# Attention scores on 32-row groups of the array in place of keys on a block diagonal: a small ViT tower on one core

## The chip, the cores and the metric

The kernel runs on 1 core of one Trainium2 chip. The time is device time in microseconds (us) of one execution, from several runs; lower is better. The profile is one more execution, taken with the hardware profiler. Engines: PE (TensorE), DVE (VectorE), ACT (ScalarE), POOL (GpSimd), SP (SyncE, which issues transfers here).

## The reference

A tower of two layers over 32 images of 37 tokens (36 patches and one class token) with 256 channels: patch embedding, a recurrent token mixer, a mixture of 8 experts, a differential attention, and a mixture of 32 experts with a shared one. The change touches the attention alone:

```python
H = 8
D = 32
scaling = D ** (-0.5)
q = (x @ Wq).reshape(B, T, 2 * H, D).transpose(0, 2, 1, 3) * scaling
kv = x @ Wkv
k, v = jnp.split(kv, 2, axis=-1)
k = k.reshape(B, T, 2 * H, D).transpose(0, 2, 1, 3)
v = v.reshape(B, T, H, 2 * D).transpose(0, 2, 1, 3)
dots = jnp.einsum('bhqd,bhkd->bhqk', q, k)
attn_w = jax.nn.softmax(dots.astype(jnp.float32), axis=-1).astype(dots.dtype)
...
attn_w = attn_w.reshape(B, H, 2, T, T)
attn_w = attn_w[:, :, 0] - lam * attn_w[:, :, 1]
attn = jnp.einsum('bhqk,bhkd->bhqd', attn_w, v)
rms = jnp.sqrt(jnp.mean(attn * attn, axis=-1, keepdims=True))
attn = gamma * (attn / (rms + EPS))
```

So each image has 16 score matrices ("components", two to a head) of 37 x 37, each a product over 32 channels.

## The kernel before, in words

One core does everything, stage after stage, with a barrier of all engines between stages. The attention has three: `phase_qkv` (norm and projections, which leave q and k as [128 channels, 4 blocks, tokens] and v by tokens, and set some buffers to zero on POOL), `phase_pairs` (scores, softmax, weighted sum), and the output projection, which is the start of the next stage.

`phase_pairs` works on 16 pairs of images (PAIRS = 16). SEQ is 37, the tokens of an image; QP is 64, the rows that an image's queries take of the 128 of a PSUM tile; GT is 74, the tokens of a pair; HD is 32, the channels of a component; G is 4, the components in a block of 128 channels. All buffers named with `[b]` are double, and b alternates with the pair t. Per pair:

- ACT `place_q` copies the queries into `q_pad` (L1808), 128 x 8 x 37, where each image's 37 queries stand in 64 columns, the others zero. ACT (L1810) and DVE `place_k` (L1842) copy the keys into `k_diag`: in a block of 4 components the keys of component g stand in rows 32g to 32g+31 and in their own 37 columns, and the rest is zero. DVE copies the row groups 0 to 2, in three instructions of 32 x 8 x 37, ACT the last one.
- PE `scores` (L1773): 8 products (2 images x 4 blocks), each over all 128 rows with 64 weight columns and 4 x 37 = 148 moving columns. Since the keys are block-diagonal, each component gets its own scores. The image chooses the half of the array's columns (`tile_position=(0, QP * img)`) and of the PSUM partitions. The result `score[b]` is two PSUM banks, and there are two such buffers.
- DVE `less_top`: the maximum over the 37 keys (L1848), and the scores less it (L1851), which frees the score buffer.
- ACT `exponentials` (L1815).
- DVE `denominators`: the sum (L1856), its reciprocal (L1858), the factor for every second component (L1861).
- POOL `combine`: the exponentials times the factors (L1882), and first plus second component of each head (two instructions of L1889), into `wts`.
- PE `turn` (L1783): 8 products that transpose the weights, ACT `copy_turned` (L1820), PE `weigh_v` (L1791): 8 products with v, ACT `copy_o` (a copy, L1825, and squares, L1828), DVE `mean_squares` (L1865).

The order on each engine is written out by `sweep`: in step s an engine does its parts one after another, each for pair s less a lag of its own. It has 21 steps on PE; the first and the last are peeled, and the middle is a loop of two steps per round. PE does scores of pair s-1, turn of s-4, weigh_v of s-5. DVE does place_k of s, less_top of s-2, denominators of s-3, mean_squares of s-6. ACT does place_q of s, exponentials of s-2, copy_turned of s-4, copy_o of s-5. POOL does combine of s-3. Between engines there are only semaphores. `scores` waits for k_placed, q_placed and topped (the maxima are taken off, so the score buffer is free); the placing waits for the scores of two pairs ago, whose buffers it overwrites.

Of the kernel before, what the change touches and what calls it, by code (L numbers as in the profile page):

```python
# [17 lines left out]
ALU = mybir.AluOpType  # L18
# [3 lines left out]
P = 128  # L22
# [22 lines left out]
QP = 64  # L45
# [1571 lines left out]
def phase_qkv(nc, c):  # L1617
# [3 lines left out]
    with ExitStack() as ctx:  # L1621
# [13 lines left out]
        with nc.Block() as block:  # L1635
# [73 lines left out]

            @block.gpsimd  # L1710
            def _(pool):
                for t in c.k_diag + c.q_pad + c.wts:
                    pool.memset(t[:], 0.0).then_inc(zeroed, 1)
                pool.wait_ge(zeroed, 6)


def sweep(eng, stages):
# [21 lines left out]
def phase_pairs(nc, c):  # L1739
# [5 lines left out]
    with ExitStack() as ctx:  # L1745
# [6 lines left out]
        wT = [sb("wT0", [GT, HEADS, GT]), c.spare[0:GT, 0:HEADS * GT].rearrange("p (h t) -> p h t", t=GT)]  # L1752

        o_sq = [c.w_o[0:GT, :, :].rearrange("p k n -> p (k n)"), c.gates[0:GT, 0:512]]
        score = [pb(f"score{b}", [P, 2, 512]) for b in range(2)]
        turned_w = pb("turned_w", [GT, 2, 512])
        o_ps = [pb(f"o{b}", [GT, 512]) for b in range(2)]
        k_placed, q_placed, scored, maxed, topped, exp_done = sem("k_placed"), sem("q_placed"), sem("scored"), sem("maxed"), sem("topped"), sem("exp_done")
        den_steps, den_done, scaled, combined = sem("den_steps"), sem("den_done"), sem("scaled"), sem("combined")
        turned, wT_done, o_out, squared, ms_done = sem("turned"), sem("wT_done"), sem("o_out"), sem("squared"), sem("ms_done")  # L1760
        by_bank = lambda ap: ap.rearrange("p (a c) t -> p a c t", a=2)
        of_pair = lambda x, rows, t: x[rows, :, bass.ds(t * 2 * SEQ, 2 * SEQ)].rearrange("p m (b t) -> p m b t", b=2)

        with nc.Block() as block:
            @block.tensor
            def _(pe):
                def scores(t, b):
                    pe.wait_ge(k_placed, t + 1)
                    pe.wait_ge(q_placed, t + 1)
                    pe.wait_ge(topped, t + 1)  # L1770
                    for img in range(2):
                        for m in range(G):
                            last = pe.matmul(score[b][QP * img:QP * img + QP, m // 2, (m % 2) * G * SEQ:(m % 2 + 1) * G * SEQ],  # L1773
                                             c.q_pad[b][:, m, img, :],
                                             c.k_diag[b][:, m, img, :, :].rearrange("p g t -> p (g t)"),
                                             start=True, stop=True, tile_position=(0, QP * img))
                    last.then_inc(scored, 1)

                def turn(t, b):
                    pe.wait_ge(combined, t + 3)  # L1780
                    pe.wait_ge(wT_done, t + 1)
                    for h in range(HEADS):
                        last = pe.matmul(turned_w[:, h // 4, (h % 4) * GT:(h % 4 + 1) * GT], c.wts[b][:, h, :],  # L1783
                                         c.pair_ident[:, :], start=True, stop=True)
                    last.then_inc(turned, 1)

                def weigh_v(t, b):
                    pe.wait_ge(wT_done, t + 2)
                    pe.wait_ge(squared, t + 1)
                    for h in range(HEADS):  # L1790
                        last = pe.matmul(o_ps[b][:, h * 64:(h + 1) * 64], wT[b][:, h, :],  # L1791
                                         c.v[:, t, h * 64:(h + 1) * 64] if isinstance(t, int) else
                                         c.v[:, bass.ds(t, 1), h * 64:(h + 1) * 64].rearrange("p o d -> p (o d)"),
                                         start=True, stop=True)
                    last.then_inc(o_out, 1)

                sweep(pe, [(1, scores), (4, turn), (5, weigh_v)])

            @block.scalar
            def _(act):  # L1800
# [4 lines left out]
                def place_q(t, b):  # L1805

                    wait_alone(c, act, scored, t + 1)
                    act.activation(c.q_pad[b][:, :, :, 0:SEQ], of_pair(c.q, slice(0, P), t), ACT.Copy)  # L1808
                    rows = slice(P - HD, P)
                    act.activation(c.k_diag[b][rows, :, :, G - 1, :], of_pair(c.k, rows, t), ACT.Copy).then_inc(q_placed, 1)  # L1810

                def exponentials(t, b):
                    act.wait_ge(topped, t + 3)
                    act.wait_ge(combined, t + 1)
                    act.activation(ex[b][:, :, :], dif[b][:, :, :], ACT.Exp, scale=HD ** -0.5).then_inc(exp_done, 1)  # L1815

# [14 lines left out]

            @block.vector
            def _(dve):
                dve.sem_inc(topped, 2)
                dve.sem_inc(ms_done, 2)

                def place_k(t, b):

                    wait_alone(c, dve, scored, t + 1)
                    for g in range(G - 1):  # L1840
                        rows = slice(HD * g, HD * g + HD)
                        last = dve.tensor_copy(c.k_diag[b][rows, :, :, g, :], of_pair(c.k, rows, t))  # L1842
                    last.then_inc(k_placed, 1)

                def less_top(t, b):
                    dve.wait_ge(scored, t + 3)
                    sc = score[b][:, :, 0:2 * G * SEQ].rearrange("p a (c t) -> p a c t", t=SEQ)
                    dve.tensor_reduce(top[b][:, :].rearrange("p (a c) -> p a c", a=2), sc, AX.X, ALU.max).then_inc(maxed, 1)  # L1848
                    dve.wait_ge(maxed, t + 1)
                    dve.wait_ge(exp_done, t + 1)  # L1850
                    dve.tensor_tensor(by_bank(dif[b][:, :, :]), sc,  # L1851
                                      by_bank(top[b][:, :].unsqueeze(2).to_broadcast([P, COMPS, SEQ])), ALU.subtract).then_inc(topped, 1)
# [13 lines left out]
                                      c.o_ms[:, bass.ds(t, 1), :].rearrange("p o h -> p (o h)"),  # L1866
                                      o_sq[b][:, :].rearrange("p (h d) -> p h d", d=64), AX.X, ALU.add).then_inc(ms_done, 1)

                sweep(dve, [(0, place_k), (2, less_top), (3, denominators), (6, mean_squares)])

            @block.gpsimd
            def _(pool):
# [23 lines left out]
def tower(nc, dram):  # L1896
    with ExitStack() as ctx:
# [60 lines left out]
        with ExitStack() as attention:  # L1958
# [8 lines left out]
            with ExitStack() as heads:  # L1967
                hb = lambda name, shape: heads.enter_context(nc.sbuf_tensor(f"at_{name}", shape, F32))
                c.q, c.k, c.v = hb("q", [P, 4, TOK]), hb("k", [P, 4, TOK]), hb("v", [GT, PAIRS, 512])

                diag, pad = 4 * 2 * 4 * SEQ, 4 * 2 * QP
                placed = [c.raw_all[:, b * (diag + pad):(b + 1) * (diag + pad)] for b in range(2)]
                c.k_diag = [x[:, 0:diag].rearrange("p (m b g t) -> p m b g t", m=4, b=2, g=4) for x in placed]
                c.q_pad = [x[:, diag:diag + pad].rearrange("p (m b t) -> p m b t", m=4, b=2) for x in placed]
                c.spare = c.raw_all[:, 2 * (diag + pad):2 * RAW]
                c.wts = [hb(f"wts{b}", [P, HEADS, GT]) for b in range(2)]
                phase(phase_qkv)
                phase(phase_pairs)
# [85 lines left out]
```

## Time and profile before

| what | value |
| --- | --- |
| time, median of 3 runs | 1182.86 us |
| lowest and highest | 1178.73 and 1185.69 us |
| time of the profiled execution | 1186.35 us |
| its span | 1184.6 us |
| phase_pairs in it | 660 to 757 us |

The profile gives one execution. A fp32 product leaves two records in it on PE, each with a weight load on PEld; the counts of its rows are counts of records. The placing writes `raw` in the rows (q_pad and k_diag lie in that buffer), `y` holds the differences and exponentials.

### The profile page before, as it was taken

What the parts mean: (1) busy time and instruction counts of PE and PEld (TensorE: products, weight loads), DVE (VectorE), ACT (ScalarE), POOL (GpSimd) and SP (SyncE); (2) the same over time, 40 slices, a digit from 0 to 9 for tenths busy, and PEclk for the clock granted to TensorE, in tenths of its full rate; (3) what the DMA queues carried; (4) which work ended last, traced back from release to release, by engine and by line L of the source; (5) the groups of instructions that cost most, each with busy time, mean ns of one, the idle gap of its engine ahead of it and who ended that gap; (6) DMA issues with size and microseconds to landing.
All of it is one profiled execution on the core that took longest, in us unless ns stands there. A gap on an engine that the chain in (4) does not pass through costs nothing. (4 is left out here: it accounts for less than half of the span.)

```text
span 1184.6 us, 15969 instructions
## 1 busy us (share of the span) xinstructions
PE 1019.3 (86%) x6027; PEld 900.9 (76%) x6027; DVE 657.3 (55%) x963; ACT 276.8 (23%) x456; POOL 355.5 (30%) x267
## 2 busy tenths in 40 slices
PE   8999576767795999999699678597599999999997
PEld 6756455555574999999587567586599999999997
DVE  1733699999657112111130699714567676767664
ACT  0332000000111211111043455311232333233321
POOL 0034544444202354544200144503113132323220
PEclk9789799998875999999789898778699999999999
DMA  8000100000006999998300000100332324242411
GB/s 290 6 1 1 36 1 0 1 0 1 24 1 237 341 328 326 331 324 271 62 1 1 1 1 0 55 1 1 115 107 96 122 80 135 68 135 67 135 41 41
DMA packets 23046, 111.99 MB, mean 95 GB/s; under 512 B 4534, under 2 KB 12406, under 8 KB 17112
## 3 DMA queue, kind: packets, MB, share of 16 engines
q0 software_dynamic: 8880, 62.40, 15.5%
q1 hardware_dynamic: 14120, 48.96, 12.3%
q8 instruction: 32, 0.52, 0.2%
q14 instruction: 14, 0.11, 0.0%
HBM read 103.81 MB, written 7.53 MB: 94 GB/s over the span
## 5 line engine op out<-in xcount | busy, mean ns | idle before, releaser
L573 PE MATMUL py<-rs,red 128*128 128x296 f32 x256 | 88.6, 474 | 52.3 <-POOL rs L648 43.4
L623 DVE TENSOR_TENSOR_SCAN state<-w,kv 128x592 f32<-128x592 f32 x64 | 123.1, 1925 | 0.0
L1479 PE MATMUL moe_pu<-hi,moe_whi 128*128 128x392 f32 (+1 forms) x408 | 107.5, 345 | 4.7 <-DVE moe_wlo L1537 4.7
L648 POOL TENSOR_TENSOR rs<-state,r 128x576 f32<-128x576 f32 x64 | 79.4, 1242 | 98.4 <-PE py L573 67.3
L1479 PE MATMUL moe_pu<-hi,moe_wlo 128*128 128x392 f32 (+1 forms) x408 | 107.1, 344 | 0.0
L1479 PE MATMUL moe_pu<-lo,moe_whi 128*128 128x392 f32 (+1 forms) x408 | 107.0, 344 | 0.0
L573 PEld LDWEIGHTS py<-rs,red 128*128 128x128 f32 x256 | 48.7, 210 | 75.2 <-POOL rs L648 56.0
L1302 DVE TENSOR_SCALAR moe_yb<-moe_ps,row_gates 128x256 f32<-128x256 f32 x26 | 12.6, 483 | 160.7 <-PE moe_ps L1225 160.7
L1213 PE MATMUL moe_ps<-moe_xt,moe_wt_area 128*128 128x128 f32 x832 | 99.0, 278 | 0.0
L1213 PEld LDWEIGHTS moe_ps<-moe_xt,moe_wt_area 128*128 128x128 f32 x832 | 97.0, 195 | 0.1
L1225 PE MATMUL moe_ps<-moe_wt_area,moe_hid 128*128 128x256 f32 x416 | 93.9, 379 | 0.0
L1445 POOL CAST moe_whi<-raw 128x1536 fp32r<-128x1536 f32 x16 | 23.5, 1469 | 232.2 <-PE moe_pd L1492 212.2
L1559 DVE TENSOR_TENSOR moe_hlo<-moe_hid,moe_hhi 128x784 fp32r<-128x784 f32 (+1 forms) x51 | 65.2, 1279 | 47.4 <-ACT moe_hhi L1529 47.4
L1553 DVE TENSOR_TENSOR moe_act_out<-moe_pu,moe_act_out 128x392 f32<-128x392 f32 (+1 forms) x102 | 57.4, 564 | 53.3 <-PE moe_pu L1479 52.9
L1225 PEld LDWEIGHTS moe_ps<-moe_wt_area,moe_hid 128*128 128x128 f32 x416 | 77.1, 190 | 9.4
L1479 PEld LDWEIGHTS moe_pu<-hi,moe_whi 128*128 128x128 f32 x408 | 75.7, 190 | 5.0 <-DVE moe_wlo L1537 5.0
L1479 PEld LDWEIGHTS moe_pu<-hi,moe_wlo 128*128 128x128 f32 x408 | 75.8, 190 | 0.0
L1479 PEld LDWEIGHTS moe_pu<-lo,moe_whi 128*128 128x128 f32 x408 | 75.7, 189 | 0.0
L1527 ACT ACTIVATE moe_act_out<-moe_pu 128x392 f32<-128x392 f32 (+1 forms) x102 | 50.8, 500 | 98.6 <-PE moe_pu L1479 98.4
L1529 ACT ACTIVATE moe_hhi<-moe_hid 128x784 fp32r<-128x784 f32 (+1 forms) x51 | 44.0, 863 | 127.7 <-DVE moe_hid L1557 127.7
L1447 POOL TENSOR_TENSOR moe_wlo<-raw,moe_whi 128x1536 fp32r<-128x1536 f32 x16 | 65.5, 4093 | 1.3
L1352 ACT ACTIVATE moe_hid<-moe_ps 128x512 f32<-128x512 f32 x52 | 31.1, 597 | 146.7 <-PE moe_ps L1213 146.6
(306 smaller groups left out, 1922.7 us busy)
## 6 DMA issues: line engine op xcount, KB each, us to landing
moe_spread<-gate_rows SPq DMA_DIRECT2D x17, 1184.0 KB, 6.5
raw<-in_moe SPq DMA_DIRECT2D x17, 768.0 KB, 7.7
x_rows<-raw SPq DMA_DIRECT2D x5, 256.0 KB, 2.2
moe_wt_area<-sums SPq DMA_DIRECT2D x5, 256.0 KB, 5.1
red<-in_red SPq DMA_DIRECT2D x1, 1024.0 KB, 10.0
sel_r<-in_sel POOLq DMA_DIRECT2D x1, 1024.0 KB, 5.4
raw<-in_wqkv SPq DMA_DIRECT2D x1, 1024.0 KB, 5.3
r<-in_patches SPq DMA_DIRECT2D x2, 432.0 KB, 4.9
```

The costliest lines, as they stand in the source:

```text
L573: last = pe.matmul(py[:, q, 0:CH], c.red[:, j, :], rs[j % SLOTS][:, q * CH:(q + 1) * CH], start=(j == 0), stop=(j == HS - 1))
L623: dve.tensor_tensor_scan(state[j % SLOTS][:, :], span(c.w, i), kv[j % SLOTS][:, :], 0.0, op0=ALU.mult, op1=ALU.add).then_inc(scanned, 1)
L648: pool.tensor_tensor(im(rs[j % SLOTS])[:, :, 1:SEQ], im(state[j % SLOTS])[:, :, 0:SEQ - 1], rv[:, :, 1:SEQ], ALU.mult).then_inc(rs_ready, 1)
L1213: last = pe.matmul(pu[b % 2][j // 4][:, j % 4, :], up_at(wt[b % WB], k, j), xt[b % 2][:, k, :], start=(k == 0), stop=(k == KH - 1))
L1225: last = pe.matmul(pd[b % 2][:, 0:C], hid[b % 2][:, j, :], down_at(wt[b % WB], j), start=(j == 0), stop=(j == UP - 1))
L1352: act.activation(hid[b % 2][:, 4 * q:4 * q + 4, :], pu[b % 2][q][:, :, :], ACT.Silu).then_inc(hid_ready, 1)
L1447: pool.tensor_tensor(wlo[b][:, :], raw[b][:, 0:WIDTH], whi[b][:, :].bitcast(F32), ALU.subtract).then_inc(split_done, 1)
L1479: last = pe.matmul(pu[j][:, 0:w], up_at(wt[b], k, j), xt[:, k, at], start=(n == 0), stop=(n == 5))
L1527: act.activation(o[:, j, 0:w], pu[bank][:, 0:w], ACT.Silu).then_inc(act_done, 1)
L1529: act.activation(hhi[q][:, :, 0:w], hid[q][:, :, 0:w], ACT.Copy).then_inc(hi_ready, 1)
L1553: dve.tensor_tensor(act_out[q][:, a, 0:w], pu[2 * a + 1][:, 0:w], act_out[q][:, a, 0:w], ALU.mult).then_inc(multiplied, 1)
L1559: dve.tensor_tensor(hlo[q][:, :, 0:w], hid[q][:, :, 0:w], hhi[q][:, :, 0:w].bitcast(F32), ALU.subtract).then_inc(hid_split, 1)
```

## The change

The keys are no longer placed on a block diagonal. ACT copies the keys of the pair as they are, all 128 rows in one instruction, into `k_now`; `place_k` on DVE is gone, with its semaphore. `scores` issues 32 products per pair in place of 8: for each block m, image and component g one product over the 32 rows of that component, with 64 weight columns and 37 moving columns, at `tile_position=(HD * g, QP * img)`. The row group g writes PSUM bank g, so the scores of a pair take four banks, and with 8 banks in all there is one score buffer where there were two: `scores` of a pair waits until DVE has taken the maxima off the pair before it. DVE reads the four banks in an order that keeps the components where they were. `phase_qkv` sets only q_pad and wts to zero.

```diff
-                for t in c.k_diag + c.q_pad + c.wts:
+                for t in c.q_pad + c.wts:
                     pool.memset(t[:], 0.0).then_inc(zeroed, 1)
-                pool.wait_ge(zeroed, 6)
+                pool.wait_ge(zeroed, 4)
...
-        score = [pb(f"score{b}", [P, 2, 512]) for b in range(2)]
+        score = pb("score", [P, G, 512])
...
-        by_bank = lambda ap: ap.rearrange("p (a c) t -> p a c t", a=2)
+        by_bank = lambda ap: ap.rearrange("p (m g) t -> p m g t", g=G)
...
                 def scores(t, b):
-                    pe.wait_ge(k_placed, t + 1)
                     pe.wait_ge(q_placed, t + 1)
                     pe.wait_ge(topped, t + 1)
-                    for img in range(2):
-                        for m in range(G):
-                            last = pe.matmul(score[b][QP * img:QP * img + QP, m // 2, (m % 2) * G * SEQ:(m % 2 + 1) * G * SEQ],
-                                             c.q_pad[b][:, m, img, :],
-                                             c.k_diag[b][:, m, img, :, :].rearrange("p g t -> p (g t)"),
-                                             start=True, stop=True, tile_position=(0, QP * img))
+                    for m in range(4):
+                        for img in range(2):
+                            for g in range(G):
+                                rows = slice(HD * g, HD * g + HD)
+                                last = pe.matmul(score[QP * img:QP * img + QP, g, m * SEQ:(m + 1) * SEQ],
+                                                 c.q_pad[b][rows, m, img, :], c.k_now[b][rows, m, img, :],
+                                                 start=True, stop=True, tile_position=(HD * g, QP * img))
                     last.then_inc(scored, 1)
...
                     act.activation(c.q_pad[b][:, :, :, 0:SEQ], of_pair(c.q, slice(0, P), t), ACT.Copy)
-                    rows = slice(P - HD, P)
-                    act.activation(c.k_diag[b][rows, :, :, G - 1, :], of_pair(c.k, rows, t), ACT.Copy).then_inc(q_placed, 1)
+                    act.activation(c.k_now[b][:, :, :, :], of_pair(c.k, slice(0, P), t), ACT.Copy).then_inc(q_placed, 1)
 
                 def exponentials(t, b):
-                    act.wait_ge(topped, t + 3)
+                    act.wait_ge(topped, t + 2)
...
-                dve.sem_inc(topped, 2)
+                dve.sem_inc(topped, 1)
...
-                def place_k(t, b):
-
-                    wait_alone(c, dve, scored, t + 1)
-                    for g in range(G - 1):
-                        rows = slice(HD * g, HD * g + HD)
-                        last = dve.tensor_copy(c.k_diag[b][rows, :, :, g, :], of_pair(c.k, rows, t))
-                    last.then_inc(k_placed, 1)
...
-                    sc = score[b][:, :, 0:2 * G * SEQ].rearrange("p a (c t) -> p a c t", t=SEQ)
-                    dve.tensor_reduce(top[b][:, :].rearrange("p (a c) -> p a c", a=2), sc, AX.X, ALU.max).then_inc(maxed, 1)
+                    sc = score[:, :, 0:4 * SEQ].rearrange("p g (m t) -> p m g t", t=SEQ)
+                    dve.tensor_reduce(top[b][:, :].rearrange("p (m g) -> p m g", g=G), sc, AX.X, ALU.max).then_inc(maxed, 1)
...
-                sweep(dve, [(0, place_k), (2, less_top), (3, denominators), (6, mean_squares)])
+                sweep(dve, [(2, less_top), (3, denominators), (6, mean_squares)])
```

On PE, where the loop of `phase_pairs` begins (one row is one kind of instruction with its output, input and count):

```order
 L1732 UNCONDITIONAL_BRANCH
 L1732 ISA
-L1773 MATMUL pr_score<-raw 64x148 x8
+L1774 MATMUL pr_score<-raw 64x37 x32
 L1780 REGISTER_ALU
 L1781 REGISTER_ALU
```

The place of scores in the step is the same; 32 instructions stand there in place of 8, and turn and weigh_v stay behind them.

On DVE, the second step of the loop of `phase_pairs`, before:

```order
L1842 COPY raw<-at_k 32x8x37
L1842 ISA
L1842 COPY raw<-at_k 32x8x37
L1842 ISA
L1842 COPY raw<-at_k 32x8x37
L1848 TENSOR_REDUCE pr_top<-pr_score 128x16
L1851 TENSOR_TENSOR y<-pr_score,pr_top 128x592
L1856 TENSOR_REDUCE pr_den<-y 128x16
L1857 ISA
L1858 RECIPROCAL pr_den<-pr_den 128x16
L1859 REGISTER_ALU
L1861 TENSOR_SCALAR pr_den<-pr_den,neg_lam 128x8
```

and the same step with the change:

```order
L1837 REGISTER_ALU
L1839 TENSOR_REDUCE pr_top<-pr_score 128x16
L1842 TENSOR_TENSOR y<-pr_score,pr_top 128x592
L1847 TENSOR_REDUCE pr_den<-y 128x16
L1848 ISA
L1849 RECIPROCAL pr_den<-pr_den 128x16
L1850 REGISTER_ALU
L1852 TENSOR_SCALAR pr_den<-pr_den,neg_lam 128x8
```

The three copies are gone from the head of the step (L1842 is the subtraction in the new numbering), and the maximum is its first work.

## Rows read from the trace of the kernel before

**Rows 1.** Busy time by engine, from the page

```profile
PE 1019.3 (86%) x6027; PEld 900.9 (76%) x6027; DVE 657.3 (55%) x963; ACT 276.8 (23%) x456; POOL 355.5 (30%) x267
```

**Rows 2.** Stretches: length, then each engine's busy us (instructions), granted clock, DMA

```profile
660.00:757.00 97.00, 70.66 (x768) 64.53 (x768) 84.22 (x144) 49.78 (x96) 41.14 (x48) 0.92 0.00 1
...
678.23:726.02 47.79, 33.85 (x405) 31.16 (x406) 45.35 (x73) 24.20 (x48) 20.88 (x25) 1.00 0.00 1
726.02:732.84 6.82, 6.82 (x46) 6.18 (x45) 6.44 (x12) 3.75 (x7) 2.57 (x3) 0.50 0.00 0
```

**Rows 3.** Timeline of one step: start us, us, engine, line, what [idle before it]

```profile
701.25 1.28 PE L1783 MATMUL pr_turned_w<-pair_ident,at_wts 128*74 128x74 f32 x16 [1.75 <-POOL at_wts L1889]
701.32 0.78 DVE L1848 TENSOR_REDUCE pr_top<-pr_score 128x16 f32<-128x592 f32 x1
702.13 0.77 DVE L1851 TENSOR_TENSOR y<-pr_score,pr_top 128x592 f32<-128x592 f32 x1
...
702.37 1.22 PE L1791 MATMUL pr_o<-at_v,pr_wT 74*74 x16
...
702.93 0.70 ACT L1815 ACTIVATE y<-y 128x592 f32<-128x592 f32 x1 [2.70 <-DVE y L1851]
...
703.52 1.78 PE L1773 MATMUL pr_score<-raw 128*64 128x148 f32 x16
703.54 0.64 ACT L1820 ACTIVATE raw<-pr_turned_w 74x592 f32<-74x592 f32 x1
...
704.04 0.68 DVE L1865 TENSOR_REDUCE o_ms<-gates 74x512 f32 x1
704.08 0.58 ACT L1825 ACTIVATE pair_area<-pr_o 74x512 f32 x1
704.27 1.18 POOL L1882 TENSOR_TENSOR y<-y,pr_den 128x592 f32<-128x592 f32 x1 [3.16 <-DVE pr_den L1861]
704.56 0.59 ACT L1828 ACTIVATE w_o<-pr_o 74x512 f32<-74x512 f32 x1
704.93 2.23 DVE L1842 COPY raw<-at_k 32x296 f32 x3 [0.21 <-issue]
705.04 0.46 ACT L1808 ACTIVATE raw<-at_q 128x296 f32 x1
705.50 0.45 ACT L1810 ACTIVATE raw<-at_k 32x296 f32 x1
705.53 1.45 POOL L1889 TENSOR_TENSOR at_wts<-y 64x296 f32<-64x296 f32 x2
...
707.11 1.28 PE L1783 MATMUL pr_turned_w<-pair_ident,at_wts 128*74 128x74 f32 x16 [1.81 <-POOL at_wts L1889]
707.18 0.77 DVE L1848 TENSOR_REDUCE pr_top<-pr_score 128x16 f32<-128x592 f32 x1
```

**Rows 4.** Single-column products in the stage before (timeline), and the stretch behind them

```profile
595.01 4.17 PE L131 MATMUL qkv_ps<-mean_w,pair_area 128*74 128x1 f32 x61
...
599.72:609.90 10.18, 8.63 (x29) 7.10 (x28) 7.79 (x15) 3.43 (x5) 0.00 (x0) 0.50 0.00 0
```

**Rows 5.** Short products elsewhere, timeline, PE

```profile
386.21 1.75 PE L1194 MATMUL moe_ps<-moe_weighed,moe_at_row 128*128 128x26 bf16 x60
```

**Rows 6.** Stretches inside one burst of scores, its own instructions: PE, PEld, clock

```profile
703.50:704.06 0.56, 0.54 (x4) 0.55 (x5) 1.00 0.00 0
704.06:704.50 0.44, 0.44 (x9) 0.44 (x8) 1.00 0.00 0
```

**Rows 7.** Timeline of PE where the granted clock is 0.50

```profile
727.55 3.28 PE L1773 MATMUL pr_score<-raw 128*64 128x148 f32 x16
...
734.01 1.28 PE L1773 MATMUL pr_score<-raw 128*64 128x148 f32 x12
```

**Rows 8.** POOL's memsets in phase_qkv, two of them of k_diag, by line

```profile
L1713 POOL MEMSET raw<- 128x1184 f32 (+1 forms) x4 | 3.0, 806 | 12.6 <-SPq L1635 12.6
```

More of the change, by code:

```diff
@@ L1754, in phase_pairs @@
         o_sq = [c.w_o[0:GT, :, :].rearrange("p k n -> p (k n)"), c.gates[0:GT, 0:512]]
-        score = [pb(f"score{b}", [P, 2, 512]) for b in range(2)]
+        score = pb("score", [P, G, 512])
         turned_w = pb("turned_w", [GT, 2, 512])
         o_ps = [pb(f"o{b}", [GT, 512]) for b in range(2)]
-        k_placed, q_placed, scored, maxed, topped, exp_done = sem("k_placed"), sem("q_placed"), sem("scored"), sem("maxed"), sem("topped"), sem("exp_done")
+        q_placed, scored, maxed, topped, exp_done = sem("q_placed"), sem("scored"), sem("maxed"), sem("topped"), sem("exp_done")
         den_steps, den_done, scaled, combined = sem("den_steps"), sem("den_done"), sem("scaled"), sem("combined")
         turned, wT_done, o_out, squared, ms_done = sem("turned"), sem("wT_done"), sem("o_out"), sem("squared"), sem("ms_done")
-        by_bank = lambda ap: ap.rearrange("p (a c) t -> p a c t", a=2)
+        by_bank = lambda ap: ap.rearrange("p (m g) t -> p m g t", g=G)
         of_pair = lambda x, rows, t: x[rows, :, bass.ds(t * 2 * SEQ, 2 * SEQ)].rearrange("p m (b t) -> p m b t", b=2)
@@ L1969, in tower @@
                 c.q, c.k, c.v = hb("q", [P, 4, TOK]), hb("k", [P, 4, TOK]), hb("v", [GT, PAIRS, 512])
[L1971 to L1975, printed above, removed]
+                pad, kept = 4 * 2 * QP, 4 * 2 * SEQ
+                placed = [c.raw_all[:, b * (pad + kept):(b + 1) * (pad + kept)] for b in range(2)]
+                c.q_pad = [x[:, 0:pad].rearrange("p (m b t) -> p m b t", m=4, b=2) for x in placed]
+                c.k_now = [x[:, pad:pad + kept].rearrange("p (m b t) -> p m b t", m=4, b=2) for x in placed]
+                c.spare = c.raw_all[:, 2 * (pad + kept):2 * RAW]
                 c.wts = [hb(f"wts{b}", [P, HEADS, GT]) for b in range(2)]
```

## The prediction

> **What bounds the kernel now.** I read the page's busy shares first: PE is the busiest engine of the whole program, DVE has 55% [rows 1]. That is an average over a dozen stages, and the change touches one of them, so the next view was the busy time by stretch. The stage that forms and applies the attention weights (phase_pairs) fills 660 to 757 us: DVE is busy 84.22 of 97.00 us, PE 70.66, ACT 49.78, POOL 41.14 [rows 2]. In its steady part, 678.23 to 726.02 us, DVE has 45.35 of 47.79 us, which is 95%, and PE 33.85 [rows 2]. The timeline of one step shows why [rows 3]: DVE starts its maximum at 701.32 and the next at 707.18, so a step is 5.86 us. It works without a gap from 701.32 to 704.72 (maximum, subtraction, sum, two small ones, mean squares: 3.40 us), and then spends 704.93 to 707.16 on three copies that put three of the four row groups of the keys on the block diagonal (2.23 us, with 0.21 us of issue ahead). PE meanwhile does the products turn and weigh_v, 701.25 to 703.52, then the scores to about 705.3, and stands idle until 707.11. The turn waits there for POOL, whose chain hangs on DVE's denominators. So DVE sets the step, and its copies are on the path.
>
> **What goes.** The three copies of each pair go: 2.23 + 0.21 = 2.4 us of DVE in each of the steps that have them all [rows 3]. What remains of DVE is 3.4 us, 3.5 with a wait between. ACT copies all 128 rows of the keys where it copied 32. The row of q, 128 partitions wide, took 0.46 us and that of k, 32 wide, 0.45 us [rows 3], both with 296 elements per partition: cost 0. ACT then has 0.70 + 0.64 + 0.58 + 0.59 + 0.46 + 0.46 = 3.43 us per step, 3.6 with its waits. POOL keeps 1.18 + 1.45 = 2.63 us. Two memsets on POOL go in the stage before [rows 8]: nothing waits for them there except POOL's own end of stage, and the stage still has its norm, at 595.01 [rows 4], and all its projections up to 660 us before it. Cost and gain 0; if that cover were gone, they would be 2 us. Maximum and subtraction read the same 592 elements per partition in another order (four banks of 148, not two of 296): 0.77 us each, unchanged.
>
> **What comes.** PE issues 32 score products per pair in place of 8. Each fp32 product leaves two records in the trace, with a weight load each: 64 in place of 16. The old 16, of 148 columns, took 1.78 us from first to last, of which the last product only lands in some 0.2 us (turn's 1.28 us overlap what follows them by 0.16): 1.6 us to issue [rows 3]. No row has a product on 32 rows beside another on other rows, so the new burst is bounded:
>
> - Dear end: one weight load after another. 64 records of a single moving column with 74 weight columns took 4.17 us for the 61 in the row, 68 ns each [rows 4]; these are paced by the weights alone. Scaled to 64 weight columns (an estimate) it is 58 ns. So 64 records take 3.7 us, 4.3 us unscaled.
> - Cheap end: the fastest rate of load and product in the trace, 60 in 1.75 us, 29 ns or a little less [rows 5]. That would be 1.7 to 1.9 us. If even that were beaten, the burst would no longer matter: ACT and DVE hold a step at 3.6 us.
> - Taken: 29 ns, 1.86 us. The old burst shows that products on two different column halves do run side by side: in its first 0.56 us four records are running or begin, in the next 0.44 us nine [rows 6]. The second half's products begin before the first half's last ones, although they stand behind them in the program, so PE looks a few records ahead. Ahead in the new order stands the next row group. I take two tiles at work at any time, each at 58 ns per record.
>
> The Trainium skill, page "TensorE: Matmul & The Clock Gate", Part 3, says that a weight load overlaps running products where the row group differs, and that products on different row groups start about 4 ns apart. Taken literally, the burst would be nearly free; that is rival B. No run shown here has different row groups at once, so the trace neither confirms nor denies it.
>
> A step on PE is then turn and weigh_v, 703.52 - 701.25 = 2.27 us, plus 1.86, plus 0.1 us for the handover from scores to turn (the one from weigh_v to scores is inside the 2.27): 4.2 us. This is more than ACT's 3.6 and DVE's 3.5, so **PE becomes the bound**.
>
> The scores have one buffer now, so scores(t+1) wait until DVE has finished with scores(t). The last product needs 0.2 us to land and DVE 0.1 + 1.6 us after it, 1.9 in all; behind scores on PE stand turn and weigh_v, 2.27 us of work that does not need the buffer. The wait is hidden, with some 0.4 us to spare. The other half of DVE's step (1.9 us) lies beside the next scores. In the first three steps, where PE has only scores to do, the cover is gone: the cycle is 1.9 + 0.2 + 1.7 = 3.8 us, where before it was copies and maximum, 2.2 + 1.6 = 3.8: no change. ACT's copies feed scores one step ahead, beside turn. The waits of turn for POOL end as well: the combination is done 2.8 us (DVE's part) + 0.2 + 2.63 = 5.6 us after its DVE step starts, and turn comes one step, the maximum with the subtraction and the scores after it, 4.2 + 1.6 + 1.9 = 7.7 us.
>
> **The sum.** Twelve of the 21 steps have all of it (steps 4 to 15): 12 x (5.86 - 4.2) = 20 us less. Against it stands the clock. At half clock a step of PE takes twice its 4.2 us, 8 us with rounding. One stretch of 6.82 us inside the steady part had the granted clock 0.50, level 1.2 GHz [rows 2], and a step of PE there went from 727.55 to 734.01, 6.5 us [rows 7], so DVE hid most of it. Uncovered, such a stretch costs 6.8 x (1 - 4.2/8) = 3.2 us, less the 0.6 already paid: 3 us. Sum: 17 us less. The profiled execution took 1186.35 us (span 1184.6), 3.5 above the median of 1182.86; 17 off it is 1169, and off the median 1166. A measurement of this kernel can tell about 0.5%, 6 us, from no change.
>
> **Rivals.**
> A, slower: **the row groups do not run side by side.** Then the change does not do what it says, and the scores are paced by 64 weight loads in a row. At 58 ns the step is 3.7 + 2.4 = 6.1 us, at 68 ns 6.7, against 5.86. That is 12 x 0.24 to 12 x 0.84 = 3 to 10 us more, and the first three steps pay another 1.9 to 2.5 us each, 6 to 7 us, since nothing covers the single buffer there; with the clock's 3 us it is 12 to 20 us, or 1195 to 1203. It decides from a burst of about 3.0 us on, 47 ns per record: there 12 x 0.5 = 6 us of gain meet 3 us in the first steps and 3 us of clock. For it: products of one tile keep 68 ns [rows 4], and both loads of a product are on the same tile. Against it: the column halves run together [rows 6], loads included. Chance 0.14.
> B, more: **all eight tiles run together**, the burst is 1 us or less, and the step is set by ACT or DVE at 3.6 us: 12 x 2.26 = 27 us less, the clock hidden again, 1156. For it: independent rows and banks; against: the look-ahead of a few records. Chance 0.17.
> C, less: **a short product costs more than its columns.** Should each record of 37 columns occupy its tile like one of some 60, the 64 of them hold the burst at 64 x 41 ns = 2.6 us (1.6 us x 60/37). The step is 5.0 us, 12 x 0.86 = 10 less, with 3 back for the clock and 2 for the first three steps: 5 less, 1178. For it: the records of one column took no less than 68 ns [rows 4]. The Trainium skill, "TensorEngine Tiling (Array Packing)", Instruction Overhead, speaks against the change in this way: a product with one free column takes as long as with 60, and tiling should not be taken from a dimension that is small. Chance 0.11.
> D, slower: **the clock.** Single-column products kept PE busy without a break from 595.01 to 599.2, and behind them the granted clock was 0.50 for 10 us [rows 4]. PE's old scores streamed 148 columns per load, the new ones 37. If the chip takes this for idleness, steps of 8 us replace those of 5.86; at 45% of the steps the gain is gone, with all of them it is 12 x 2.1 = 26 us more, 1209. Against it: turn and weigh_v stay, and PE's pauses shrink. Chance 0.08 for more than half the steps.
>
> **How the numbers follow.** The forecast, a burst of 1.7 to 2.3 us, has 0.50: 1166. Faster by over 0.5% are forecast, B, and a third of C: 0.71. The rest of C gives 0.08 for no change, as it lies less than 6 us off, and a little of D. A and most of D give 0.21 for slower. The range runs from B's 1156 over C to 1190, which takes in A between its deciding point and about 55 ns per record, and leaves out the rest of A and of D, under 0.2.
>
> **What would show it.** Right: no copy of at_k on DVE; DVE below 80% in the steady part; PE above 90%, turn without an idle time before it; the score burst from its first record to the first of turn 1.8 to 2.1 us; maxima 4.2 us apart. A shows as a burst over 3.4 us, B as one near 1 us and ACT without waits, C as about 41 ns per record, D as the granted clock of 0.50 over most of the stage. I am wrong altogether if DVE still sets the step, waiting for scores that wait for it, with PE idle between.

## The result, and the profile after

The changed kernel takes 1154.3 us (median of 4 runs); the kernel before, run beside it, 1183.7. The ratio is 0.974, with a 95% interval of 0.969 to 0.978: 31 us less (29 by the medians). That is faster, as forecast, by nearly twice what was forecast, and below the low end of the range (1156). The ratio leaves out one slow run of the changed kernel, the profiled one of 1166.5 us, and takes in a fifth of 1147.6.

The excess of the profiled execution lies ahead of the stage that was changed: its stage starts at 670.40 us, where a second profile of the same kernel (e8) has 662.18, and its granted clock was 0.83 in the first 132 us, where that of e8 was 0.90. It is read here inside phase_pairs only. That stage ran from 670.40 us (ACT's first copy) to 736.94 (DVE's last mean squares), 66.5 us, where the kernel before took from 659.95 to 756.68, 96.7. The 30.2 us of difference are about the whole result.

The busy times by stretch, the stage and its steady part (answering [rows 2]: length, PE, PEld, DVE, ACT, POOL busy, granted clock):

```profile
670.00:737.00 67.00, 53.47 (x1536) 50.61 (x1536) 53.07 (x96) 48.22 (x96) 41.18 (x48) 0.88 0.01 2
...
686.00:722.00 36.00, 33.15 (x1020) 31.50 (x1018) 33.50 (x62) 30.59 (x63) 26.52 (x32) 1.00 0.00 1
```

DVE has lost 31 us of work in the stage (84.22 to 53.07) and is still the busiest in the steady part, 33.50 of 36.00 us, 93%; PE is at 92% and ACT at 85%. The timeline of one step (answering [rows 3]):

```profile
699.26 0.69 ACT L1814 ACTIVATE y<-y 128x592 f32<-128x592 f32 x1
699.45 0.76 DVE L1839 TENSOR_REDUCE pr_top<-pr_score 128x16 f32<-128x592 f32 x1
...
700.24 0.77 DVE L1842 TENSOR_TENSOR y<-pr_score,pr_top 128x592 f32<-128x592 f32 x1
...
701.16 0.86 PE L1774 MATMUL pr_score<-raw 32*64 32x37 f32 x64 [0.19 <-DVE y L1842]
...
701.95 1.29 PE L1783 MATMUL pr_turned_w<-pair_ident,at_wts 128*74 128x74 f32 x16
...
702.32 0.68 DVE L1856 TENSOR_REDUCE o_ms<-w_o 74x512 f32 x1
702.32 1.18 POOL L1873 TENSOR_TENSOR y<-y,pr_den 128x592 f32<-128x592 f32 x1 [0.55 <-DVE pr_den L1852]
702.42 0.44 ACT L1809 ACTIVATE raw<-at_k 128x296 f32 x1
...
702.92 0.76 DVE L1839 TENSOR_REDUCE pr_top<-pr_score 128x16 f32<-128x592 f32 x1
```

From maximum to maximum it is 702.92 - 699.45 = 3.47 us; the steps are shorter and longer in turn, 3.30 to 3.50 us. DVE goes straight from the mean squares to the next maximum. The new number is the burst of scores: 64 records from 701.16 to the first of turn at 701.95, 0.79 us, or 12.3 ns a record. I had put it at 1.86 us. PE waits 0.19 us for DVE's subtraction before it: the single buffer, seen at work.

Where the 30.2 us come from can be read off the first, the fourth and the fourteenth maximum. Before:

```profile
665.36 0.77 DVE L1848 TENSOR_REDUCE pr_top<-pr_score 128x16 f32<-128x592 f32 x1
...
677.99 0.77 DVE L1848 TENSOR_REDUCE pr_top<-pr_score 128x16 f32<-128x592 f32 x1
...
736.32 0.78 DVE L1848 TENSOR_REDUCE pr_top<-pr_score 128x16 f32<-128x592 f32 x1
```

and with the change:

```profile
672.48 0.78 DVE L1839 TENSOR_REDUCE pr_top<-pr_score 128x16 f32<-128x592 f32 x1 [3.46 <-PE pr_score L1774]
...
681.34 0.78 DVE L1839 TENSOR_REDUCE pr_top<-pr_score 128x16 f32<-128x592 f32 x1
...
716.52 0.76 DVE L1839 TENSOR_REDUCE pr_top<-pr_score 128x16 f32<-128x592 f32 x1
```

From the stage's start to the first maximum it was 5.4 us and is 2.1, 3.3 less. The next three steps took 12.6 us and take 8.9, 3.8 less. The ten after them took 58.3 us and take 35.2, 23.2 less. What follows is the same (20.4 us both times).

At the start of the stage the granted clock was 0.50 for 17 us (from 668.66 to 685.73), and there a burst takes 1.2 us:

```profile
677.16 1.19 PE L1774 MATMUL pr_score<-raw 32*64 32x37 f32 x64 [1.77 <-DVE y L1842]
680.11 1.18 PE L1774 MATMUL pr_score<-raw 32*64 32x37 f32 x64 [1.77 <-DVE y L1842]
```

### The profile page after: what moved, and what is told of

It reads as the page before. It is cut to its first block and busy times, and to the rows that moved or that the text cites. A ratio compares the mean times of both kernels' runs of the same rounds, so it can differ in the third digit from the quotient of the medians.

```text
span 1164.8 us, 17414 instructions
## 1 busy us (share of the span) xinstructions
PE 1009.8 (87%) x6795; PEld 890.6 (76%) x6795; DVE 629.3 (54%) x915; ACT 275.2 (24%) x456; POOL 353.9 (30%) x265
## 5 line engine op out<-in xcount | busy, mean ns | idle before, releaser
L573 PE MATMUL py<-rs,red 128*128 128x296 f32 x256 | 85.7, 461 | 54.2 <-POOL rs L648 45.3
L623 DVE TENSOR_TENSOR_SCAN state<-w,kv 128x592 f32<-128x592 f32 x64 | 125.9, 1969 | 0.0
L1302 DVE TENSOR_SCALAR moe_yb<-moe_ps,row_gates 128x256 f32<-128x256 f32 x26 | 12.6, 484 | 161.0 <-PE moe_ps L1225 161.0
```

Of the source, the lines that this page charges most:

```text
L573: last = pe.matmul(py[:, q, 0:CH], c.red[:, j, :], rs[j % SLOTS][:, q * CH:(q + 1) * CH], start=(j == 0), stop=(j == HS - 1))
L623: dve.tensor_tensor_scan(state[j % SLOTS][:, :], span(c.w, i), kv[j % SLOTS][:, :], 0.0, op0=ALU.mult, op1=ALU.add).then_inc(scanned, 1)
```

## The experiments

The question after the result was why the burst is so short, and which part of the change earned what. A tile here is one row group of 32 rows in one column half of the array; the changed kernel uses eight of them. Four kernels first, against 1186.2 us of the kernel before.

**e1, column halves alternate.** One row group for 16 records in a row:

```diff
-                    for m in range(4):
-                        for img in range(2):
-                            for g in range(G):
+                    for g in range(G):
+                        for m in range(4):
+                            for img in range(2):
```

> The changed kernel with its 32 score products in another order: row group outermost, then block, then image, so that neighbours in the program differ only in the column half and 16 records in a row use one row group. Theory 1 (tiles near each other in the program run side by side, each at about 58 ns per record): two tiles at work, 29 ns per record, a burst of 1.9 us, a step of 4.2 us on PE; 12 x (4.2 - 3.45) = 9 us more than the changed kernel, so some 20 us under the kernel before. Rival 2 (a record on 32 rows is cheap by itself, whatever its neighbours): the burst stays at 0.8 us and the time at the changed kernel's 1154 us.

**e2, row groups alternate.** The same lines as `for img`, `for m`, `for g`:

```diff
-                    for m in range(4):
-                        for img in range(2):
+                    for img in range(2):
+                        for m in range(4):
                             for g in range(G):
```

> The same with the image outermost, then block, then component: four row groups in turn, one column half for 32 records. Theory 1: four tiles at work, 58 / 4 = 15 ns per record, a burst of 0.95 to 1.0 us; a step of DVE's 3.4 us still covers it, so within 3 us of the changed kernel. Rival 2: 0.8 us and no change either. Rival 3 (it is the column halves that overlap, as in the kernel before, and row groups do not): 58 ns per record, a burst of 3.7 us, a step of 6.1 us, a time above the kernel before.

**e3, one tile at a time.** `for g`, `for img`, `for m`:

```diff
-                    for m in range(4):
-                        for img in range(2):
-                            for g in range(G):
+                    for g in range(G):
+                        for img in range(2):
+                            for m in range(4):
```

> The same with component outermost, then image, then block: eight records in a row on one tile before the next tile's. Theory 1: 58 ns per record, less where a tile's last records overlap the next one's first; a burst of 3.0 to 3.7 us, a step of 5.4 to 6.1 us; 0 to 12 us over the kernel before. Rival 2: burst 0.8 us and 1154 us. If it is near 2.6 us (41 ns), short products on one tile cost their 60 columns.

Measured: e1 had 1165.2, 1166.8, 1193.2 and 1200.5 us in four runs, too far apart for a ratio; e2 1154.3 us, ratio 0.975 (0.971 to 0.978); e3 1218.1 us, ratio 1.029 (1.024 to 1.034), slower than the kernel before. The same 32 products, the same work on every other engine, and 64 us between two orders.

Timelines of PE, e1:

```profile
697.49 1.29 PE L1783 MATMUL pr_turned_w<-pair_ident,at_wts 128*74 128x74 f32 x16
...
699.86 1.46 PE L1774 MATMUL pr_score<-raw 32*64 32x37 f32 x64
701.25 1.29 PE L1783 MATMUL pr_turned_w<-pair_ident,at_wts 128*74 128x74 f32 x16
```

e2:

```profile
697.61 1.01 PE L1774 MATMUL pr_score<-raw 32*64 32x37 f32 x64 [0.27 <-DVE y L1842]
698.55 1.29 PE L1783 MATMUL pr_turned_w<-pair_ident,at_wts 128*74 128x74 f32 x16
```

e3, from one burst to the next, and the first 100 us of its stage as a stretch (the whole stage is 136.4 us long, with a mean granted clock of 0.53):

```profile
706.39 4.24 PE L1774 MATMUL pr_score<-raw 32*64 32x37 f32 x64
710.56 2.30 PE L1783 MATMUL pr_turned_w<-pair_ident,at_wts 128*74 128x74 f32 x16
712.66 2.22 PE L1791 MATMUL pr_o<-at_v,raw 74*74 x16
714.81 4.24 PE L1774 MATMUL pr_score<-raw 32*64 32x37 f32 x64
```

```profile
656.80:756.20 99.40, 94.07 (x1132) 91.95 (x1133) 39.51 (x70) 31.67 (x64) 28.79 (x34) 0.50 0.00 1
```

Bursts from first record to first of turn: e1 1.39 us, 21.7 ns a record; e2 0.94 us, 14.7 ns; the changed kernel's 12.3 ns; all at full clock. So the order counts, and rival 2 falls. Row groups run side by side without any alternation of column halves (e2), and rival 3 falls. Theory 1 has e2 to the nanosecond (15), but its unit is wrong, since e1 has 21.7 where it said 29: that e2 came out is luck. In e1 the step is then 701.25 - 697.49 = 3.76 us (turn to turn), set by PE as the sum of its parts: 1.39 + 2.27 + 0.1.

e3 shows something else besides. Its burst of 4.17 us is 65 ns a record, but at the granted clock 0.50, level 1.2 GHz, at which PE stayed for 99.4 us on end although it was busy for 94.07 of them. Turn and weigh_v take nearly twice their time too, and 8.42 us per step make it the slowest kernel here. One burst of e3 fell into a short stretch at full clock:

```profile
756.20:759.60 3.40, 3.40 (x79) 3.29 (x79) 1.21 (x2) 2.34 (x5) 2.00 (x3) 1.00 0.00 0
```

```profile
756.57 2.47 PE L1774 MATMUL pr_score<-raw 32*64 32x37 f32 x64
758.97 1.78 PE L1783 MATMUL pr_turned_w<-pair_ident,at_wts 128*74 128x74 f32 x16
```

It took 758.97 - 756.57 = 2.40 us, 37.5 ns a record.

e1's profile, of the 1165 us run, had 0.50 for the first 30.7 us of the stage and 1.00 from then on. Its two long runs had a lower clock over the whole execution (0.886 and 0.881, against 0.910 in the other two), so the low clock lasted longer in them; that this was in phase_pairs is likely but not shown, as they have no profile.

**e4, the kernel before without DVE's copies.** Keys of row groups 0 to 2 are left out, so its scores are not right.

```diff
-                    pe.wait_ge(k_placed, t + 1)
...
-                sweep(dve, [(0, place_k), (2, less_top), (3, denominators), (6, mean_squares)])
+                sweep(dve, [(2, less_top), (3, denominators), (6, mean_squares)])
```

> The kernel before, with its 8 products of 148 columns and two score buffers, but without DVE's three copies per pair: keys of row groups 0 to 2 are not placed, so their scores are zero. Theory 1 (the copies set the step, and then the burst of 1.6 us does): a step of 1.6 + 2.27 + 0.1 = 4.0 us on PE, 12 x 1.86 = 22 us under the kernel before, 1161 us. Rival 4 (the shorter burst gives nothing, DVE's copies are all of it): a step of 3.45 us and all of the change's 30 us.

Measured 1163.7 us, ratio 0.983 (0.977 to 0.989): 20 us less, within 13 to 27. Its stage is 72.3 us long in the profile (660.49 to 732.81), 24.4 less than before. The step, scores to scores (timeline of PE):

```profile
697.14 1.78 PE L1772 MATMUL pr_score<-raw 128*64 128x148 f32 x16
...
701.13 1.78 PE L1772 MATMUL pr_score<-raw 128*64 128x148 f32 x16
```

3.99 us against 4.0 from the sum of PE's parts, and 20 to 24 us against 22. Theory 1 holds: without the copies PE's step of 1.6 us of scores and 2.4 of the rest sets the pace.

Four more, against 1187.4 us of the kernel before.

**e5, the short burst with DVE's copies.**

```diff
+                    for g in range(G - 1):
+                        rows = slice(HD * g, HD * g + HD)
+                        last = dve.tensor_copy(c.k_now[b][rows, :, :, :], of_pair(c.k, rows, t))
+                    last.then_inc(k_placed, 1)
...
-                    act.activation(c.k_now[b][:, :, :, :], of_pair(c.k, slice(0, P), t), ACT.Copy).then_inc(q_placed, 1)
+                    act.activation(c.k_now[b][P - HD:P, :, :, :], of_pair(c.k, slice(P - HD, P), t), ACT.Copy).then_inc(q_placed, 1)
```

> The changed kernel with DVE's three copies of 32 rows put back (into k_now as they are, ACT copies the last 32 rows): the short burst alone. Theory 1 (DVE sets the step before and after, and the short burst only matters once the copies are gone): a step of 3.4 + 2.4 = 5.8 us, the time of the kernel before, within 6 us; the single score buffer may cost a little more, since maximum and scores can't overlap. Rival (the burst is worth its 0.8 us per step by itself): 12 x 0.8 = 10 us under the kernel before.

Measured 1190.1 us, ratio 1.003 (0.999 to 1.006). The maxima stand 697.17 - 691.30 = 5.87 us apart, as before (timeline of DVE and PE):

```profile
691.30 0.78 DVE L1848 TENSOR_REDUCE pr_top<-pr_score 128x16 f32<-128x592 f32 x1
...
693.03 1.18 PE L1775 MATMUL pr_score<-raw 32*64 32x37 f32 x64 [1.25 <-DVE y L1851]
694.14 2.30 PE L1784 MATMUL pr_turned_w<-pair_ident,at_wts 128*74 128x74 f32 x16
696.24 2.22 PE L1792 MATMUL pr_o<-at_v,pr_wT 74*74 x16
...
697.17 0.78 DVE L1848 TENSOR_REDUCE pr_top<-pr_score 128x16 f32<-128x592 f32 x1
```

The burst of 1.18 us is one at half clock: over 670 to 740 us the mean granted clock of this profile was 0.57, with the same products in the same order as in the changed kernel. A whole step of PE took 5.4 us there (693.03 to 698.46), just under DVE's 5.8. DVE waited for PE's scores only 0.9 us in those 70 us, so the low clock isn't what holds the steps at 5.8 to 5.9. The profiled stage is longer than that of the kernel before by 5.5 us (102.3), 4.6 of them at its end, where the last pairs have no copies left and the clock was low for part of the time.

So the copies alone give 20 us, the short burst alone nothing, both 31: the burst is worth 11 us by the times, 6 by the stages in the profiles (72.3 to 66.5 us), and only once the copies are off DVE. The intervals of the times leave room for both figures.

**e6 and e7, full rows.** e1's and e3's order, with all 128 rows in each product (the four components of a block are summed):

```diff
-                                rows = slice(HD * g, HD * g + HD)
                                 last = pe.matmul(score[QP * img:QP * img + QP, g, m * SEQ:(m + 1) * SEQ],
-                                                 c.q_pad[b][rows, m, img, :], c.k_now[b][rows, m, img, :],
-                                                 start=True, stop=True, tile_position=(HD * g, QP * img))
+                                                 c.q_pad[b][:, m, img, :], c.k_now[b][:, m, img, :],
+                                                 start=True, stop=True, tile_position=(0, QP * img))
```

> The e1 kernel with each of its 32 products over all 128 rows in place of 32 (the four components of a block are then summed, so the scores are other numbers); 64 weight columns, 37 moving columns and the alternation of column halves stay. Theory 5 (a record is paced by what it streams, about 31 ns for 37 columns, and by its weight load only where 128 rows are loaded): 58 ns per record and tile, two tiles, 29 ns, a burst of 1.9 us and a step of 4.2 us. Rival 6 (rows don't matter, the load of 64 weight columns costs the same for 32 rows and 128): the burst of e1, 1.4 us, 22 ns per record.

> The e3 kernel (eight records in a row on one tile) over all 128 rows. e3 kept the granted clock at 0.50 for its whole stage with PE busy 95% of it. Theory 7 (the clock falls because little of the array works: 32 rows at a time): with 128 rows the clock stays at 1.00 for most of the stage, 58 ns per record, a burst of 3.7 us, a step of 6.1 us, 1190 to 1200 us. Rival 8 (it falls because few columns are streamed per load): half clock here too, a burst of 7 us, a step over 11 us, above 1260 us.

Measured: e6 1174.7 us, ratio 0.990 (0.987 to 0.994); e7 1178.0 us, ratio 0.993 (0.989 to 0.996). Timelines of PE, e6:

```profile
697.99 2.06 PE L1773 MATMUL pr_score<-raw 128*64 128x37 f32 x64
699.99 1.29 PE L1782 MATMUL pr_turned_w<-pair_ident,at_wts 128*74 128x74 f32 x16
```

and e7, with its last and longest stretch of one clock:

```profile
696.58 2.48 PE L1773 MATMUL pr_score<-raw 128*64 128x37 f32 x64
698.99 1.29 PE L1782 MATMUL pr_turned_w<-pair_ident,at_wts 128*74 128x74 f32 x16
```

```profile
680.40:752.10 71.70, 65.72 (x1288) 63.87 (x1286) 48.35 (x86) 43.56 (x84) 36.32 (x43) 1.00 0.00 1
```

e6 has 2.00 us, 31 ns a record, as theory 5 says in sum (29), against 21.7 for 32 rows: rows matter where two halves alternate, and rival 6 falls. But e7, eight on one tile, has 2.41 us, 37.7 ns, not 58. So my price of a weight load, scaled from 74 weight columns, was wrong by itself: a record with 64 weight columns and 128 rows needs at most 38 ns on one tile, and two tiles bring that to 31, not to half. e7's expected time, 1190 to 1200 us, was missed with it.

e3 and e7 can be compared directly. At full clock they have 37.5 and 37.7 ns. At 0.50, the first burst of the stage, e3 and then e7:

```profile
656.83 4.24 PE L1774 MATMUL pr_score<-raw 32*64 32x37 f32 x64 [5.25 <-ACT raw L1809]
```

```profile
660.01 4.24 PE L1773 MATMUL pr_score<-raw 128*64 128x37 f32 x64 [5.25 <-ACT raw L1808]
```

They are the same at either clock: one tile after another, 32 rows cost what 128 cost. What makes a record of 32 rows cheaper is other tiles at work beside it (e1 against e6). So at full clock e3's step would be that of e7, 4.7 us, and its time near 1178 us (an estimate from e7). That puts some 40 of e3's 64 us over the changed kernel down to the clock, and the rest to its order.

e7's clock was 1.00 in all but about 17 us at its start, with the order, the columns and the weight columns of e3; only the rows of a product differ. Rival 8 falls. The pair came out as theory 7 has it (all four runs of e3 took over 1215 us, all ten of e7 under 1185), but one pair of kernels does not show more than that.

**e8, the changed kernel once more.**

> The changed kernel as it is, for a second profile and time beside the others of this call: 1154 us within 4, a step of 3.4 us, the burst 0.82 us at full clock.

Measured 1154.9 us, ratio 0.973 (0.968 to 0.978); the stage from 662.18 to 728.30, 66.1 us.

**What holds the step now.** Four kernels on top of the changed one; the kernel before took 1184.5 us beside e9 and e10, and 1185.1 beside e11 and e12. e9 moves DVE's third small operation to POOL:

```diff
-                    dve.tensor_scalar(den[b][:, 1::2], den[b][:, 1::2], c.neg_lam[:, 0:1], None, ALU.mult).then_inc(den_done, 1)
...
+                    pool.tensor_scalar(den[b][:, 1::2], den[b][:, 1::2], c.neg_lam[:, 0:1], None, ALU.mult).then_inc(lam_done, 1)
```

> The changed kernel with DVE's third small operation per pair (the factor for every second component, 0.23 us and its waits) moved to POOL, ahead of its combination. The changed kernel's step is 3.4 to 3.5 us, with DVE at 3.40 and ACT at 3.41 us of work. Theory (DVE and ACT bound it together): DVE falls to 3.1 us, ACT holds the step at 3.4 us, the time stays within 2 us of the changed kernel. Rival (DVE alone sets the step): 3.2 us, 12 x 0.25 = 3 us less.

e10 leaves out ACT's copy of the keys as well, so all its scores are zero, and sets `k_now` to zero with two memsets on POOL in the stage before:

```diff
-                    act.activation(c.k_now[b][:, :, :, :], of_pair(c.k, slice(0, P), t), ACT.Copy).then_inc(q_placed, 1)
```

> e9 without ACT's copy of the keys as well (k_now stays zero, so all scores are zero; two memsets on POOL come back in the stage before). ACT has 2.97 us of work per step, DVE 3.1, POOL 2.9, PE 0.82 + 2.3 + 0.1 = 3.2. Theory (four engines within 0.3 us of each other): a step of 3.2 us, PE the bound, 12 x 0.2 = 2 to 3 us under the changed kernel. Rival (something else holds the step, such as the single score buffer): the step stays at 3.4 us.

Measured: e9 1154.8 us, ratio 0.976 (0.973 to 0.979); e10 1153.0 us, ratio 0.974 (0.972 to 0.976). Both as the changed kernel, and in both the maxima stay 3.43 us apart. For e9 that was expected, for e10 not: with work taken off DVE and ACT the step did not move, and my theory of four engines near each other failed there. The timeline of e10 shows, beside PE's wait for DVE, one that the steps of the changed kernel don't have:

```profile
696.84 0.86 PE L1774 MATMUL pr_score<-raw 32*64 32x37 f32 x64 [0.22 <-DVE y L1841]
...
697.97 0.68 DVE L1852 TENSOR_REDUCE o_ms<-w_o 74x512 f32 x1 [0.31 <-ACT w_o L1826]
```

DVE waits for ACT's squares, PE for DVE's subtraction. That makes a ring: subtraction, scores, turn and weigh_v, ACT's squares, mean squares, and the next maximum and subtraction. e11 (made from e9) and e12 (from e10) cut it by taking the mean squares a step later:

```diff
-                sweep(dve, [(2, less_top), (3, denominators), (6, mean_squares)])
+                sweep(dve, [(2, less_top), (3, denominators), (7, mean_squares)])
```

> e9 with DVE's mean squares taken one step later (lag 7 in place of 6). Both e9 and e10 kept the changed kernel's step of 3.43 us, although DVE and then ACT had less to do: DVE now waits 0.3 us for ACT's squares and PE 0.2 to 0.3 us for DVE's subtraction. Theory 9 (a ring over two steps holds them: subtraction, the next scores through the single buffer, turn, weigh_v, ACT's copy and squares, mean squares, maximum and subtraction; 6.8 us per two steps): a step later the ring is cut, and ACT's 3.41 us of work set the step: 3.4 us still, DVE with waits for scores in place of squares. Rival: 3.2 us.

> e10 (no copy of the keys on ACT, scores zero) with the mean squares one step later. Theory 9: with the ring cut and ACT at 2.97 us, PE sets the step, 0.82 + 2.3 + 0.1 = 3.2 us, and the maxima stand 3.2 us apart. Rival 10 (the step is held by something else, such as the buffer's own turn of subtraction, scores and maximum): 3.4 us as in e10.

Measured: e11 1156.2 us, ratio 0.973 (0.965 to 0.981); e12 1155.5 us, ratio 0.974 (0.968 to 0.981). The waits of DVE for squares and of PE for DVE are gone; the step of e12 is 3.15 and 3.12 us at first and then 3.36 on average. Timeline of e12:

```profile
701.92 1.28 PE L1783 MATMUL pr_turned_w<-pair_ident,at_wts 128*74 128x74 f32 x16 [0.25 <-POOL at_wts L1878]
...
702.02 0.31 POOL L1868 TENSOR_SCALAR pr_den<-pr_den,neg_lam 128x8 f32<-128x8 f32 x1 [0.23 <-POOL at_wts L1878]
...
705.41 0.31 POOL L1868 TENSOR_SCALAR pr_den<-pr_den,neg_lam 128x8 f32<-128x8 f32 x1 [0.28 <-POOL at_wts L1878]
```

So the ring was real, and behind it stands POOL: its four instructions are 2.94 us, but from one 0.31 us operation to the next it is 705.41 - 702.02 = 3.39 us, with 0.45 us of waits between its own instructions that my 2.9 left out. Neither theory 9's 3.2 nor rival 10's cause is what e12 shows, and no version beat the changed kernel by what can be measured.

One thing these four can't tell: all of them have the operation of 0.31 us on POOL, and with it POOL's own round of 3.39 us lies just under the 3.43 of e9 and e10. What the changed kernel, whose POOL has 2.63 us of work, would gain from less work on DVE or ACT alone was not tried.

## Why the prediction was wrong

**What held.** The copies were on the path, and their removal is worth what the sum of PE's parts gave for the old burst (e4: step 3.99 of 4.0 us). ACT's wider copy costs nothing (0.44 us for 128 rows against 0.45 for 32). Maximum and subtraction kept their 0.76 and 0.77 us. That the memsets cost nothing was not tried by itself; two memsets put back (e10 and e12) left the time where it was. The single buffer costs PE 0.19 us of waiting in the step shown (2.8 us over ten steps), beside DVE's work.

**The step that failed: the price of the new burst.** "I take two tiles at work at any time, each at 58 ns per record" gave 1.86 us; it is 0.79. Two errors stand in it. The unit, 58 ns, was scaled from products with 74 weight columns (68 ns); a record with 64 weight columns and 128 rows measures 37.7 ns even on one tile (e7), and one with 32 rows 37.5 (e3). And more tiles than two work at once: 21.7 ns with two column halves in turn, 14.7 with four row groups, 12.3 with all eight tiles. My "cheap end" of 29 ns, the fastest rate in the trace before, was no end: those 60 products all stood on the full width of the array.

From it followed the second error, "PE becomes the bound". With 0.79 us PE's step is 3.2 us, below DVE's 3.4, and DVE, which has no idle time in the steady steps, goes on at its own pace: 3.4 us and not 4.2. The sign that I gave for my being wrong altogether, DVE still setting the step, came in part: DVE sets it, but by its own work and not by waiting for scores. Another sign, "PE above 90%", came too (92%), although PE was not the bound. That DVE is not alone in it is what e9 shows: with 0.23 us less on DVE the step stayed, held by the ring and by POOL at nearly the same length.

The outcome is rival B (chance 0.17), whose sum was 27 us less, 1156; it had 12 steps of 5.86 us come down to 3.6. Ten steps were that long, and they came down to 3.5 on average, which is 23.2 us. The other 7.1 lie at the stage's start, where I had said "no change": the first maximum comes 3.3 us sooner, as it no longer stands behind DVE's copies for three pairs, and the next three steps took 2.5, 5.1 and 5.1 us, not the 3.8 that I had put for them, and take 3.0 each.

The rule that I cited beside rival B, that products on different row groups run nearly free of each other (the Trainium skill, "TensorE: Matmul & The Clock Gate", Part 3), is borne out in kind by e2 against e6 and e7. In size the whole burst is not the 4 ns per product that the Trainium skill has there: it is 64 records at 12.3 ns, 24.7 ns per fp32 product. By those 4 ns alone the 32 products would issue in some 0.13 us (an estimate from that page of the Trainium skill); the measurement decides. The rule against tiling a small dimension (the Trainium skill, "TensorEngine Tiling (Array Packing)", Instruction Overhead) would have made rival C right (2.6 us); the burst of 0.79 contradicts it for this shape.

**The rivals.** A asked for row groups that don't overlap; e2 excludes it. Its price (1195 to 1203 us) was met and passed by another way: e3, where the program keeps to one tile. D, the clock, did not come in the changed kernel: 17 us of 0.50 around its stage, as in the kernel before (6.8 + 3.4 + 6.8). But e3 shows that it was a real danger, one order of three loops away: 0.50 for nearly its whole stage and 64 us over the changed kernel, of which some 40 are the clock's. The forecast charged the clock with 3 us for a stretch at 0.50 in the steady part. None fell there in the profile of the changed kernel, which has 1.00 from 685.73 to 736.90. Had one come, DVE would not have covered it: PE's step at half clock is 5.4 us (e5), above DVE's 3.4.

## What to carry to other kernels

Where small products can be put on tiles of their own, write neighbours in the program onto different tiles: the same 32 products took 0.79, 0.94, 1.39 or 2.40 us at full clock by their order alone, and the slowest of these orders had half the clock for most of its stage besides (4.2 us). Price a removed operation together with what comes next in line: the copies gave 20 us and the burst 0 when tried alone, 31 together. And when the cost of a new shape is not in the trace, the fastest rate seen with another shape is not its lower bound.

## What the runs showed of the hardware that was not expected

- Records of 32-row, 64-column tiles with 37 moving columns follow each other at 12.3 ns (eight tiles in turn), 14.7 ns (four row groups), 21.7 ns (two column halves) and 37.5 ns (one tile); with 128 rows at 31 ns (two halves) and 37.7 ns (one tile). All of these are at full clock; what sets the 12.3 ns is not shown. One tile after another, 32 rows cost what 128 rows cost, at full clock and at half (4.24 us for 64 records in both). A record with a 74-column weight load took 68 ns [rows 4]; one with 64 columns, on a column half, takes little more than half of that (37.7).
- PE was busy 94.07 of 99.40 us in e3 and its clock stayed at the 1.2 GHz level for all of these; with 128 rows in place of 32 (e7) it was at 2.4 GHz for 71.7 us on end. In e5, with the changed kernel's own products and order, the mean granted clock was 0.57 over 70 us of the stage, where the changed kernel had 1.00 for the last 51 us of its stage. What decides it is not shown.
